# The query tiles of a 12-head attention kernel are stored token by token, six heads of one parity innermost

### What does this kernel compute?

```python
qkv = (x @ qkv_w.T).reshape(b, n, 3, HEADS, HEAD_DIM).transpose(2, 0, 3, 1, 4)
q, k, v = (qkv[0], qkv[1], qkv[2])
attn = jnp.einsum('bhqd,bhkd->bhqk', q, k) * scale
r_p_k = tab_kv[iv] + tab_kh[ih]          # row part + column part
attn = attn + jnp.einsum('bhqd,qkd->bhqk', q, r_p_k) * scale
attn = jax.nn.softmax(attn, axis=-1)
out = jnp.einsum('bhqk,bhkd->bhqd', attn, v)
r_p_v = tab_vv[iv] + tab_vh[ih]
out = out + jnp.einsum('bhqk,qkd->bhqd', attn, r_p_v)
```

### Which lines change?

The tiles of the queries are laid out as tokens by pairs instead of pairs by tokens. Every reader gets a view with the old order of axes. The two writers walk both operands in the order of the new layout. The values and the number of instructions are the same. A head pair's neighbouring tokens are now 24 bytes apart, and the six pairs of one token lie side by side.

```diff
+def by_pair(t):
+
+    return t[:].rearrange("p s r -> p r s")
+
+
+def by_token(t):
+
+    return t.rearrange("p r s -> p s r")
...
-        q_hi[1] = sb("q_hi1", [128, PAIRS, S], F32R)
-        q_lo[1] = sb("q_lo1", [128, PAIRS, S], F32R)
+        q_hi[1] = by_pair(sb("q_hi1", [128, S, PAIRS], F32R))
+        q_lo[1] = by_pair(sb("q_lo1", [128, S, PAIRS], F32R))
...
-        q_hi[0] = sb("q_hi0", [128, PAIRS, S], F32R)
-        q_lo[0] = sb("q_lo0", [128, PAIRS, S], F32R)
+        q_hi[0] = by_pair(sb("q_hi0", [128, S, PAIRS], F32R))
+        q_lo[0] = by_pair(sb("q_lo0", [128, S, PAIRS], F32R))
...
-                        copy(hi[:, pairs, :], whole, SCALE).then_inc(moved_hi["q"], 1)
+                        copy(by_token(hi[:, pairs, :]), by_token(whole), SCALE).then_inc(moved_hi["q"], 1)
...
-                    ins = eng.scalar_tensor_tensor(out=lo[:, pairs, :], in0=whole, scalar=SCALE,
-                                                   in1=hi[:, pairs, :].bitcast(F32), op0=ALU.mult, op1=ALU.subtract)
+                    ins = eng.scalar_tensor_tensor(out=by_token(lo[:, pairs, :]), in0=by_token(whole),
+                                                   scalar=SCALE, in1=by_token(hi[:, pairs, :]).bitcast(F32), op0=ALU.mult, op1=ALU.subtract)
```

### What did one profiled run look like?

One profiled execution on the slowest core, in us unless ns is written; L12 is line 12 of the kernel. 1 busy time (PEld: TensorE's weight loads), 2 busy tenths in 40 slices (PEclk: granted clock), 3 DMA queues, 4 the chain that ended last, 5 costly groups with the idle time before them and its releaser, 6 DMA issues.

```text
span 530.7 us, 11868 instructions
## 1 busy us (share of the span) xinstructions
PE 492.0 (93%) x4448; PEld 463.9 (87%) x4448; DVE 371.1 (70%) x956; ACT 340.8 (64%) x926; POOL 185.0 (35%) x177
## 2 busy tenths in 40 slices
PE   3977898999999999999999999999999888799997
PEld 3966897899999999999999999999998777799996
DVE  5775447877987798778878886887788898732220
ACT  3454577876768667775777587767766767444431
POOL 3903624613362255316432632363146452000000
PEclk9979699999999999999999999999999999799999
DMA  8725021003100300030012002100210200000000
GB/s 227 116 34 136 2 33 30 1 3 45 17 2 1 59 4 2 6 55 1 2 16 46 2 2 32 30 2 2 33 29 16 91 2 1 1 11 21 31 30 31
DMA packets 14163, 15.99 MB, mean 30 GB/s; under 512 B 7581, under 2 KB 11876, under 8 KB 13892
## 3 DMA queue, kind: packets, MB, share of 16 engines
q1 hardware_dynamic: 13962, 15.17, 14.5%
q10 hardware_dynamic: 144, 0.07, 0.1%
HBM read 7.36 MB, written 2.36 MB: 18 GB/s over the span
## 4 chain that ended last, share of the span: by engine, by line
PE 72%; DVE 12%; ACT 5%; SPq 4%; issue 3%; POOL 2%; DMA 1%; DVEq 0%; POOLq 0%
PE bank L989 19%; PE bank L1044 10%; PE bank L1018 8%; PE bank L1008 7%; PE bank L1174 6%; PE bank L1115 6%; PE bank L1038 5%; PE bank L1031 4%; PE bank L1033 3%; PE bank L1032 3%; DVE OT L634 3%; DVE negmax L830 2%; ACT P L668 2%; DVE PT_lo L175 2%; SPq L428 2%
## 5 line engine op out<-in xcount | busy, mean ns | idle before, releaser
L508 POOL TENSOR_TENSOR P<-P,rden 128x512 f32<-128x512 f32 x96 | 98.9, 1042 | 228.5 <-DVE rden L835 228.5
L668 ACT ACTIVATE P<-bank,negmax 128x256 f32<-128x256 f32 x192 | 89.2, 471 | 11.3 <-DVE negmax L830 10.1
L677 ACT ACTIVATE PT_hi<-bank 128x512 fp32r<-128x512 f32 x96 | 57.4, 598 | 57.0 <-PE bank L1018 56.8
L634 DVE TENSOR_TENSOR OT<-bank,OT 64x225 f32<-64x225 f32 (+2 forms) x224 | 84.7, 378 | 5.4 <-PE bank L1038 0.5
L830 DVE TENSOR_REDUCE negmax<-bank 128x2 f32<-128x512 f32 x96 | 61.6, 683 | 18.1 <-PE bank L1008 18.0
L1018 PE MATMUL bank<-ident,P 128*128 128x128 f32 x384 | 62.2, 285 | 11.2 <-DVE PT_lo L175 9.8
L175 DVE TENSOR_TENSOR PT_lo<-bank,PT_hi 128x512 fp32r<-128x512 f32 x96 | 65.3, 681 | 9.7 <-ACT PT_hi L677 9.3
L1044 PE MATMUL bank<-q_hi,key_hi 128*34 128x90 f32 (+3 forms) x272 | 60.7, 251 | 3.7 <-DVE k_lo L593 2.9
L1031 PE MATMUL bank<-PT_hi,V_hi 128*128 128x256 f32 x192 | 61.7, 321 | 1.6 <-ACT OT L686 0.3
L1018 PEld LDWEIGHTS bank<-ident,P 128*128 128x128 f32 x384 | 42.3, 143 | 21.9 <-issue 10.7
L1044 PE MATMUL bank<-q_lo,key_hi 128*34 128x90 f32 (+3 forms) x272 | 61.2, 252 | 0.0
(11 more groups left out here) (110 smaller groups left out, 1240.9 us busy)
## 6 DMA issues: line engine op xcount, KB each, us to landing
rel_whole<-rel_stage SPq DMA_DIRECT2D x32, 96.0 KB, 3.4
rel_whole<-rel_stage SPq DMA_DIRECT2D x32, 90.0 KB, 2.9
out<-OT SPq DMA_DIRECT2D x8, 192.0 KB, 2.0
raw_sb<-in_qkw SPq DMA_DIRECT2D x3, 384.0 KB, 7.7
raw_sb<-in_qkw SPq DMA_DIRECT2D x6, 192.0 KB, 7.6
val_raw<-in_val_rel SPq DMA_DIRECT2D x3, 264.0 KB, 5.7
pw_sb<-in_proj_w SPq DMA_DIRECT2D x1, 576.0 KB, 4.5
rel_whole<-in_w SPq DMA_DIRECT2D x1, 576.0 KB, 4.3
```

What stands on the lines that cost most here:

```text
L508: pool.tensor_tensor(P[h % 3][:], P[h % 3][:], rden[:, h % 4, :].unsqueeze(2).to_broadcast([128, TC, S]), ALU.mult).then_inc(probs_scaled, 1)
L634: ins = eng.tensor_tensor(dst, src, dst, ALU.add)
L668: ins = act.activation(P[h % 3][:, t, :], score_bank[h % 2][:, t * S:t * S + S], ACT.Exp, bias=negmax[:, h % 4, t:t + 1], accum_out=den[:, ...
```

### What were the times without the change?

| what | value |
|---|---|
| time, median of 3 runs | 532.9 us (532.02 to 532.97) |
| the profiled execution: its own time | 532.53 us |
| its span in the trace | 530.7 us |
| mean granted TensorE clock | 0.977 |
| PE busy | 492.0 us (93%) |
| DVE busy | 371.1 us (70%) |
| ACT busy | 340.8 us (64%) |
| POOL busy | 185.0 us (35%) |
| chain that ended last | PE 72%, DVE 12%, ACT 5%, DMA queue 4%, issue 3%, POOL 2% |
| of it, line 1044 (`rel_keys`) | 10% |
| of it, line 1008 (`scores`) | 7% |

### What did the forecast say?

The prediction took TensorE as the bound: at most 25 us saved in the relative keys, 3 us allowed for slower score loads, 15 to 20 us net, 12 us counted on at the end, giving 521 us, range 511 to 536 us.

### Faster or slower?

Slower: a run takes 1.7% more time than it did.

| what | before | after |
|---|---|---|
| time, median | 532.82 us | 541.25 us |
| ratio, 95% interval | | 1.0167 (1.0148 to 1.0186) |
| span of the profiled execution | 530.7 us | 539.4 us |
| mean granted TensorE clock | 0.977 | 0.98 |
| PE busy | 492.0 us | 503.8 us |

The kernel became 8.4 us slower. TensorE is busy for 11.8 us more and idle for 3.1 us less, which makes the 8.7 us that the span grew. The other engines' work is nearly unchanged. `rel_keys` is line 1054 after the change, and `scores` is line 1018.

A forecast was written before the change was run, and what follows sets the result against it.

The forecast's parts named there:

- TensorE sets the pace there: Where the change acts, the chain of waits runs through tiles "a" and "b" as unbroken PE work.
- the reads of six pairs 1024 bytes apart: Relative keys' matmuls: these reads explain 0.68 and 0.95 ns a column, against 0.47 in projections read side by side.
- They could come down to 42 and 48 ns, at most 25 us: Relative keys' row and column matmuls, from 61 and 97 ns: 408 x 19 ns + 360 x 49 ns saved at most.
- write PSUM in runs of six values: Column matmuls of the relative keys: these short writes may keep part of their surplus time; no size given.
- the strided load takes 122 ns and is just about hidden: Scores' weight load: 128 tokens at 0.95 ns, behind the previous pair's stream, with a pair following every 0.12 us.
- 10 ns for each of 288 pairs, 3 us: Scores' pairs: allowance for slowed weight loads over 8 x 6 x 6 pairs, set against the relative keys' saving.
- The two halves' loads start together, so they run together: Scores: both halves of a pair start loads and matmuls together, a pair following every 0.12 us.
- The road to slower that the forecast named: Scores: strided halves' loads don't overlap, 244 instead of 120 ns a pair, 36 us, near 545 us; slower overall 0.18.
- The writers cost nothing: The queries' two writers move the same elements, so no change was expected there.
- Not all that TensorE saves arrives; 12 us of 15 to 20: In these steps ScalarE, VectorE and GpSimd's scaling follow closely, so some of PE's net saving turns into waiting.

### Why was the prediction wrong?

The main cause, outright: the scores take 128 tokens of the queries as their stationary operand. The new layout puts these tokens 24 bytes apart, and such a weight load takes about 228 ns instead of about 115 ns. Before the change a load of 115 ns lay just under the stream of 117 ns before it, with nothing to spare, so all of the added time shows: sixteen score matmuls take 1.80 us instead of 1.14 us, 48 times, 31.7 us of TensorE time. The matmuls of the relative keys, whose moving operand the new layout puts side by side, give back 18.7 us of it. With only the scores' loads strided and the old layout elsewhere, the kernel took 556.02 us against 532.3 us. With the new layout and only these loads side by side it took 518.75 us. The change with both took 541.25 us.

Point by point:

- *TensorE sets the pace there, and the reads of six pairs 1024 bytes apart are what make the relative keys' matmuls slow.* Right. With the pairs side by side a row matmul went from 61 to 46 ns and a column matmul from 97 to about 61 ns.
- *They could come down to 42 and 48 ns, at most 25 us.* About right as the bound it was given as: 18.7 us came. The row matmul is 0.51 ns a column, the column matmul 0.60 ns. The column matmuls still write PSUM in runs of six values, which the forecast named, and they also still read in runs of six, since a column's tokens are five tokens apart in the storage; the row matmuls read and write runs of thirty. Which of the two holds the column matmuls' last 13 ns wasn't tried.
- *At the worst pace of a stream, 0.95 ns a column, the strided load takes 122 ns and is just about hidden; 10 ns for each of 288 pairs, 3 us.* This is the step that failed, a term mis-sized about tenfold: each of the 288 pairs grew by 110 ns, 31.7 us. The pace of a stream was carried over to a load. A load is slower than a stream even side by side: about 115 ns for 128 values, 0.9 ns each, where a stream has 0.47 ns a column. The stride of 24 bytes doubled that to 1.8 ns. That the load had no slack could not be seen in the start times, since load and stream were nearly equal; it showed when two of the four score terms streamed half as many columns in the old layout, and sixteen matmuls still took 1.11 to 1.12 us. The page "TensorE: Matmul & The Clock Gate" of the Trainium skill, section "LDWEIGHTS (loading the stationary operand)", has a load at the number of its columns over 1.2, in ns, which gives an estimate of 107 ns for 128 columns. The 115 ns measured side by side agree roughly; the 228 ns measured at 24 bytes are twice the estimate, and here the measurement decides.
- *The two halves' loads start together, so they run together.* Right. With one half strided and the other side by side, the latter ran ahead at 0.12 us a matmul. The road to slower that the forecast named, 244 ns a pair because the halves' loads follow each other, had nearly the right size (228 ns) by luck, for the wrong reason: with a single half strided the scores still took 1.80 us.
- *The writers cost nothing.* Right for the end. ScalarE's copy of the high queries did go from 597 to 652 ns (median of 24), 1.3 us of its time in all; but the kernel with these writers and loads side by side, at 518.75 us, was the fastest of all.
- *Not all that TensorE saves arrives; 12 us of 15 to 20.* Right in kind: 13.6 us of the 18.7 us saved arrived with the loads side by side. Added time doesn't all arrive either: 23.7 us of 31.7 us with only the loads strided.

Where the rest went shows in TensorE's idle time, the span less its busy time. It was 38.7 us before the change. With the new layout and loads side by side TensorE was busy for 17.3 us less and idle for 2.8 us more (span 516.2 us, busy 474.7 us). With the old layout and strided loads it was busy for 25.8 us more and idle for 4.6 us less (span 551.9 us, busy 517.8 us). With the change itself it was idle for 3.1 us less. The profile's page names the two groups of matmuls before which the idle time moved most; the last figures are the idle us before the group and what ended most of it. Before the change:

```profile
L1018 PE MATMUL bank<-ident,P 128*128 128x128 f32 x384 | 62.2, 285 | 11.2 <-DVE PT_lo L175 9.8
L1031 PE MATMUL bank<-PT_hi,V_hi 128*128 128x256 f32 x192 | 61.7, 321 | 1.6 <-ACT OT L686 0.3
```

and after it:

```profile
L1028 PE MATMUL bank<-ident,P 128*128 128x128 f32 x384 | 61.6, 283 | 5.4 <-DVE PT_lo L185 5.3
L1041 PE MATMUL bank<-PT_hi,V_hi 128*128 128x256 f32 x192 | 61.4, 320 | 4.5 <-ACT OT L696 4.2
```

The first group turns the probabilities, the second weighs the values with them. TensorE waits 5.8 us less for VectorE (`PT_lo`) and 2.9 us more, mostly for ScalarE (`OT`). With the new layout and loads side by side the first wait was 10.9 us again, and with the old layout and strided loads it was 5.3 us, so it follows the length of the scores and not the layout.

### What carries over to other kernels?

- When a tile is read both as a moving and as a stationary operand, price the new layout for each reader by itself. A layout that makes the moving read cheaper (18.7 us here) may cost more in the weight loads (31.7 us of TensorE time here).
- A load hidden under a stream isn't free to grow. Find its own length first: shorten the stream in one experiment and see whether the pace follows. If it doesn't, the load sets the pace already or is about to, and its increase will show in full. Here half the stream for two of four terms changed sixteen matmuls from 1.14 to 1.12 us, and a load longer by 0.11 us made each pair longer by 0.11 us.
- A stride isn't costly as such: loads at 8 bytes left the scores at 1.15 us (520.0 us in one run) and 24 bytes doubled the load. A layout with a small stride is worth a look before the idea is given up: with loads side by side the same change measured 2.5% less than the kernel before. That is a bound and no finished kernel, since its loads took other queries than the reference's.

### What did the runs show of the hardware that was not expected?

- A weight load of 128 fp32r values takes about 115 ns side by side and about 228 ns at a stride of 24 bytes; at 8 bytes its record is as long as side by side (0.20 against 0.19 us, 0.32 us at 24 bytes). A stream of such values runs at 0.47 ns a column side by side and, with six values 1024 bytes apart for each token, at no worse than 0.95 ns.
- Loads and streams on the upper and the lower 64 partitions don't go in step: for five matmuls one half went on at 0.12 us each while the other took 0.23 us.
- Two score terms could stream half as many columns without changing the time of the kernel before (532.36 against 532.9 us, one run each).
